# Token stage of an audio tower: the norm arithmetic on GpSimd split into three chains and the passes put in another order

## The diff under test

The chain of 28 instructions becomes three chains on GpSimd: group norms (11), latent scales (8) and layer norm (8). In each, the reciprocal root starts from GpSimd's power operation with one Newton step behind it, where it was an integer seed with three steps. The pipeline is four passes deep: the first GELU, the depthwise taps and the pointwise product of a clip lie in the pass after its convolution, the second GELU and the layer norm in the next, the projections in the third and the latent norms in the fourth. Within a pass the first GELU comes ahead of the second copy pair of the convolution's output on ScalarE. TensorE's order ends with the pointwise product; the latents' transposes come behind conv 3, the first half of the projection ahead of it. The input's float16 halves are made two passes ahead, not one, and the tail passes keep their chains on GpSimd.

```diff
+def rsqrt_by_power(pool, link, y, v, power, t):
+
+    link(pool.tensor_tensor(y, v, power, ALU.pow))
+    link(pool.tensor_tensor(t, y, y, ALU.mult))
+    link(pool.tensor_tensor(t, t, v, ALU.mult))
+    link(pool.tensor_scalar(t, t, -0.5, 1.5, ALU.mult, ALU.add))
+    link(pool.tensor_tensor(y, y, t, ALU.mult))
+
...
-    GELU1, DW, GELU2, HID, PROJ, NORM = 1, 2, 3, 4, 5, 6
+    AHEAD, MID, HID, PROJ, TAIL = -2, 1, 2, 3, 4
...
-        GN_STEPS, LN_STEPS, NORM_STEPS = 23, 25, 28
+        GN_STEPS, LN_STEPS, RMS_STEPS = 11, 8, 8
...
-        def norms(eng, i, passed=None, between={}):
...
                 act.activation(keep[f"{n}_h"][:, at], raw[n][:, at], ACT.Copy, scale=scales[n]
                                ).then_inc(w_hi[n], 1)
+            def x_high(b, p):
+                act.wait_ge(x_loaded, b * 32 + 32)
+                need(act, conv_done, b * 4 - 4, 4 * B)
...
-                    need(act, conv_done, i * 4, 4 * B)
-                    act.activation(x_h[1 - p][:, :], x_f[:, :], ACT.Copy).then_inc(x_hi, 1)
                 if isinstance(i, int) and i == 0:
                     weights_high("pw")
                 if isinstance(i, int) and i == 2:
                     act.wait_ge(w_loaded["consts"], 16)
                     act.activation(keep["ident_h"][:, :], ident, ACT.Copy).then_inc(ident_done, 1)
                 if ok(0):
+                    copy_y1(i, p, 0)
+                if isinstance(i, int) and i == 0:
+                    x_high(1, 1)
+                if ok(PROJ):
+                    hidden_high(i - PROJ, 0)
+                if ok(0):
                     copy_y1(i, p, 1)
                 if ok(PROJ):
                     hidden_high(i - PROJ, 1)
+                if ok(MID):
+                    act.wait_ge(gn_step, i * GN_STEPS)
+                    need(act, dw_step, (i - MID) * DW_TAPS, B * DW_TAPS)
+                    act.activation(g1[:, DW_PAD:DW_PAD + T], y1[1 - p][:, :], ACT.Gelu, bias=c12[:, 1:2],
+                                   scale=c12[:, 0:1]).then_inc(gelu1_done, 1)
                 if ok(0):
                     copy_y1(i, p, 2)
...
+                if ok(HID):
+                    b = i - HID
+                    act.wait_ge(gn_step, i * GN_STEPS)
                     for hf in range(2):
                         act.activation(resid[:, bass.ds(b * D + hf * CHUNK, CHUNK)], pw_ps[hf][:, :],
                                        ACT.Gelu, bias=c12[:, 3:4], scale=c12[:, 2:3]).then_inc(gelu2_done, 1)
...
+                if ok(TAIL):
+                    b = i - TAIL
+                    act.wait_ge(kn_done, b + 1)
+                    act.activation(keep["kc_h"][:, bass.ds(b * P, P)], k_n[:, :], ACT.Copy, scale=KC_S
+                                   ).then_inc(kc_hi, 1)
+                if ok(0):
+                    copy_y1(i, p, 3)
+                if ok(TAIL):
+                    b = i - TAIL
                     act.wait_ge(tail1_done, b + 1)
                     act.activation(keep["qct_h"][:, :, bass.ds(b * P, P)],
                                    turn_ps[:, 0:QR].rearrange("p (k n) -> p k n", k=QT),
                                    ACT.Copy, scale=QC_S).then_inc(t1_hi, 1)
                     act.activation(keep["kct_h"][:, bass.ds(b * P, P)], turn_ps[:, QR:QR + P],
                                    ACT.Copy, scale=KC_S).then_inc(t1_hi, 1)
-                    act.activation(keep["kc_h"][:, bass.ds(b * P, P)], k_n[:, :], ACT.Copy, scale=KC_S
-                                   ).then_inc(kc_hi, 1)
+                if ok(MID):
+                    b = i - MID
+                    act.wait_ge(dw_step, b * DW_TAPS + DW_TAPS)
+                    need(act, pw_done, b * 2, 2 * B)
+                    act.activation(dw_h[:, :], dw[:, :], ACT.Copy, scale=DW_S).then_inc(dw_hi, 1)
+                if ok(AHEAD) and (not isinstance(i, int) or i != -1):
+                    x_high(i - AHEAD, p)
                 if ok(HID):
                     b = i - HID
-                    act.wait_ge(norm_step, (i - 1) * NORM_STEPS + LN_STEPS)
+                    act.wait_ge(ln_step, b * LN_STEPS + LN_STEPS)
                     need(act, ht_done, b * 2, 2 * B)
-                    act.activation(hid[:, :], resid[:, bass.ds(b * D, D)], ACT.Identity, bias=c3[:, 1:2],
-                                   scale=c3[:, 0:1]).then_inc(hid_done, 1)
+                    act.activation(hid[:, :], resid[:, bass.ds(b * D, D)], ACT.Identity, bias=lc[:, 0:1],
+                                   scale=ly[:, 0:1]).then_inc(hid_done, 1)
+                if ok(TAIL):
+                    b = i - TAIL
+                    act.wait_ge(tail2_done, b + 1)
+                    act.activation(keep["kr_h"][:, bass.ds(b * P, P)], turn_ps[:, 0:P], ACT.Copy,
+                                   scale=KR_S * UN).then_inc(t2_hi, 1)
                 if ok(PROJ):
                     b = i - PROJ
                     act.wait_ge(proj_done, b + 1)
-                    need(act, norm_step, i * NORM_STEPS, (LAST + NORM) * NORM_STEPS)
+                    need(act, rms_step, b * RMS_STEPS, B * RMS_STEPS)
                     need(act, ss_done, b * 2, 2 * B)
                     act.activation(junk[:, :], q_ps[:, 0:QR], ACT.Square, scale=UN * QR ** -0.5,
                                    accum_out=ss[:, 0:1]).then_inc(ss_done, 1)
                     act.wait_ge(ss_done, b * 2 + 1)
                     act.activation(junk[:, 0:KVR], kv_ps[:, 0:KVR], ACT.Square, scale=UN * KVR ** -0.5,
                                    accum_out=ss[:, 1:2]).then_inc(ss_done, 1)
...
             weights_high("wc")
-            act.wait_ge(zeroed, 5)
-            pipeline(act, body, -1, lags, NORM)
+            act.wait_ge(zeroed, ZEROED)
+            pipeline(act, body, AHEAD, lags, TAIL)
         @block.gpsimd
         def _(pool):
...
             pool.memset(g1[:, DW_PAD + T:], 0.0).then_inc(zeroed, 1)
             pool.memset(st[:, :], 1.0).then_inc(zeroed, 1)
-            pool.memset(st3[:, :], 1.0).then_inc(zeroed, 1)
-            pool.memset(ss[:, :], 1.0).then_inc(zeroed, 1)
+            pool.memset(half[:, :], -0.5).then_inc(zeroed, 1)
+            pool.memset(keep["mean_mat"][:, :], 1.0 / P).then_inc(zeroed, 1)
+
+            def x_low(b, p):
+                wait_apart(pool, pool_passed, (x_hi, b + 1))
+                pool.tensor_tensor(x_l[p][:, :], x_f[:, :], x_h[p][:, :], ALU.subtract).then_inc(x_lo, 1)
+
+            def group_norms(i):
+                waits = [(s_copied, i)]
+                if not isinstance(i, int) or i >= 2:
+                    waits.append((gelu1_done, i - MID if not isinstance(i, int) else min(i - MID, B)))
+                if not isinstance(i, int) or i >= 3:
+                    waits.append((gelu2_done, i * 2 - 2 * HID))
+                wait_apart(pool, pool_passed, *waits)
+                link = Chain(pool, gn_step, i - 1, GN_STEPS, pool_passed)
+                mean, sq = s[:, 0:4:2], s[:, 1:4:2]
+                link(pool.tensor_tensor(msq[:, :], mean, mean, ALU.mult))
+                link(pool.tensor_tensor(msq[:, :], sq, msq[:, :], ALU.subtract))
+                link(pool.tensor_scalar(gv[:, :], msq[:, :], 0.0, GN_EPS * GN_SCALE ** 2, ALU.max, ALU.add))
+                rsqrt_by_power(pool, link, gy[:, :], gv[:, :], half[:, :], gt[:, :])
+                scale, bias = c12[:, 0:4:2], c12[:, 1:4:2]
+                link(pool.tensor_tensor(scale, gy[:, :], params[:, GN1:GN1 + 4:2], ALU.mult))
+                link(pool.tensor_tensor(msq[:, :], mean, scale, ALU.mult))
+                link(pool.tensor_tensor(bias, params[:, GN1 + 1:GN1 + 4:2], msq[:, :], ALU.subtract))
+                assert link.n == GN_STEPS
+
+            def latent_scales(b):
+                waits = [(ss_done, b * 2 + 2)]
+                if not isinstance(b, int) or b >= 1:
+                    waits.append((rinv_done, b))
+                wait_apart(pool, pool_passed, *waits)
+                link = Chain(pool, rms_step, b, RMS_STEPS, pool_passed)
+                link(pool.tensor_scalar(rv[:, :], ss[:, :], 1e-30, None, ALU.max))
+                rsqrt_by_power(pool, link, ry[:, :], rv[:, :], half[:, :], rt[:, :])
+                link(pool.tensor_tensor(nrm[:, :], rv[:, :], ry[:, :], ALU.mult))
+                link(pool.tensor_scalar(nrm[:, :], nrm[:, :], LN_S * AW_S, RMS_EPS * LN_S * AW_S,
+                                        ALU.mult, ALU.add))
+                assert link.n == RMS_STEPS
+
+            def layer_norm(b):
+                waits = [(bn3_step, b * 3 + 3)]
+                if not isinstance(b, int) or b >= 1:
+                    waits.append((hid_done, b))
+                wait_apart(pool, pool_passed, *waits)
+                link = Chain(pool, ln_step, b, LN_STEPS, pool_passed)
+                link(pool.tensor_scalar(lv[:, :], st3[:, 1:2], LN_EPS, None, ALU.add))
+                rsqrt_by_power(pool, link, ly[:, :], lv[:, :], half[:, 0:1], lt[:, :])
```

(195 more changed lines are left out.)

74 lines of the change are left out of this document (6 added, 68 removed).

## The program it belongs to

```python
x = inputs["x"]                                     # (16, 64, 2048)
h = conv1d(x, conv_in_w, stride=1, pad=3)           # 64 -> 128 channels, 7 taps
h = gelu(groupnorm1(h, gn1_w, gn1_b))               # mean and variance over a whole clip
h = conv1d(h, dw_w, stride=2, pad=2, groups=128) + dw_b[None, :, None]   # 5 taps
h = conv1d(h, pw_w)                                 # 128 x 128, pointwise
h = gelu(groupnorm1(h, gn2_w, gn2_b))               # (16, 128, 1024), kept as the residual

n = layernorm(h)                                    # start of the attention layer
q_c = rmsnorm(n @ w_qa, g_qa)                       # 384 wide
kv = n @ w_kva
k_c = rmsnorm(kv[..., :128], g_kva)
k_rope = rotary(kv[..., 128:])                      # 64 wide
...
h = h + attention(q_c, k_c, k_rope)
h = h + ffn(layernorm(h))
```

## The kernel as it stood

| what | value |
|---|---|
| time, median of 3 runs | 2289.25 us (2289.16 to 2292.49) |
| profiled execution, span | 2284.6 us |
| TensorE busy | 2044.3 us (89%) |
| VectorE busy | 1380.6 us (60%) |
| ScalarE busy | 841.8 us (37%) |
| GpSimd busy | 327.2 us (14%) |
| 300 to 360 us, busy of 60 us: TensorE, VectorE, ScalarE, GpSimd | 44.78, 40.19, 24.89, 27.21 us |

### One profiled run, no edit

The page is one execution under the profiler, slowest core; times in us unless marked ns, Lnnn a source line. Parts: engine busy times, 40 slices in busy tenths (PEclk is TensorE's granted clock), DMA queues, the critical chain, the costliest instruction groups (busy, mean ns, idle before and its releaser), DMA issues. The chain is left out here.

```text
span 2284.6 us, 44575 instructions
## 1 busy us (share of the span) xinstructions
PE 2044.3 (89%) x12980; PEld 1177.2 (52%) x12980; DVE 1380.6 (60%) x2951; ACT 841.8 (37%) x2212; POOL 327.2 (14%) x773
## 2 busy tenths in 40 slices
PE   5577777666999999999999999999999999869888
PEld 2244444444555555555555555555555555534444
DVE  3566667665666666666666666666666666555453
ACT  3344444423433334334433443334334433321111
POOL 3654444410000000000000000000000000043331
PEclk9888888778999999999999999999999999989999
DMA  4121111001000000000000000000000000020000
GB/s 128 37 49 29 34 37 37 34 1 67 18 18 17 33 17 17 17 33 17 17 18 32 17 17 33 17 17 17 33 17 17 1 1 0 1 112 37 28 37 37
DMA packets 11977, 65.18 MB, mean 29 GB/s; under 512 B 1681, under 2 KB 1937, under 8 KB 9745
## 3 DMA queue, kind: packets, MB, share of 16 engines
q1 hardware_dynamic: 11920, 64.47, 9.0%
HBM read 56.07 MB, written 8.39 MB: 28 GB/s over the span
## 5 line engine op out<-in xcount | busy, mean ns | idle before, releaser
L1111 PE MATMUL out_ps<-m_h,ot_h 128*128 (+1 forms) x1024 | 388.5, 379 | 6.6 <-DVE ot_l L908 1.7
L1112 PE MATMUL out_ps<-m_l,ot_h 128*128 (+1 forms) x1024 | 388.1, 379 | 0.0
L1113 PE MATMUL out_ps<-m_h,ot_l 128*128 (+1 forms) x1024 | 388.1, 379 | 0.0
L958 DVE SCALAR_TENSOR_TENSOR resid<-out_ps,resid 128x512 f32 (+1 forms) x256 | 176.7, 690 | 202.6 <-PE out_ps L1113 201.9
L882 ACT ACTIVATE prob<-s_ps,nmx 128x128 f32<-128x128 f32 x512 | 180.8, 365 | 219.6 <-DVE nmx L978 219.6
L829 ACT ACTIVATE pt_h<-pt_ps 128x512 f16<-128x512 f32 x128 | 76.4, 597 | 445.7 <-PE pt_ps L1144 445.7
L1282 POOL TENSOR_SCALAR fv<-fst 128x1 f32<-128x1 f32 x16 | 3.4, 214 | 1527.8 <-DVE fst L1318 1526.5
L908 DVE SCALAR_TENSOR_TENSOR qp_l<-qp_ps,qp_h 128x512 f16<-128x512 f32 (+1 forms) x126 | 87.2, 692 | 164.7 <-ACT qp_h L829 164.7
L1111 PEld LDWEIGHTS out_ps<-m_h,ot_h 128*128 128x128 f16 x1024 | 100.1, 98 | 124.4 <-issue 14.5
L1113 PEld LDWEIGHTS out_ps<-m_h,ot_l 128*128 128x128 f16 x1024 | 100.2, 98 | 117.0
L1112 PEld LDWEIGHTS out_ps<-m_l,ot_h 128*128 128x128 f16 x1024 | 100.0, 98 | 106.8
(11 more groups left out here) (267 smaller groups left out, 4623.5 us busy)
## 6 DMA issues: line engine op xcount, KB each, us to landing
wide<-heads_in SPq DMA_DIRECT2D x32, 928.0 KB, 4.6
wide<-x_in SPq DMA_DIRECT2D x32, 512.0 KB, 6.2
tower_out<-result SPq DMA_DIRECT2D x16, 512.0 KB, 2.6
stage<-wb_in SPq DMA_DIRECT2D x8, 512.0 KB, 8.1
resid<-wqk_in SPq DMA_DIRECT2D x1, 2304.0 KB, 11.5
raw_ha<-ha_in SPq DMA_DIRECT2D x1, 544.0 KB, 3.5
bias<-bias_in SPq DMA_DIRECT2D x1, 512.0 KB, 8.3
raw_lb<-lb_in SPq DMA_DIRECT2D x1, 512.0 KB, 13.6
```

The source lines that it names most:

```text
L958: dve.scalar_tensor_tensor(out=resid[:, at], in0=out_ps[hf][:, :], scalar=1.0 / (O_S * M_S), in1=resid[:, at], op0=ALU.mult, op1=ALU.add). ...
L1111: pe.matmul(out_ps[hf][:, :], ot_h[:, h, :], m_h[:, at], start=h == 0, stop=False)
L1112: pe.matmul(out_ps[hf][:, :], ot_h[:, h, :], m_l[:, at], start=False, stop=False)
L1113: last = pe.matmul(out_ps[hf][:, :], ot_l[:, h, :], m_h[:, at], start=False, stop=h == HEADS - 1)
```

## On the chip

Faster: a run takes 2.3% less time than it did.

The changed kernel takes 2237.14 us (median; 2235.58 to 2238.83) against 2289.2 us: a ratio of 0.9772, 95% interval [0.9758, 0.9786]. The time lies in the range that was forecast. The profiled spans are 2236.1 and 2284.6 us. The first product of the attention part starts at 497.72 us, where it started at 545.53 us, so 47.8 us of the 48.5 us are the token stage's.

The account below looks back on a forecast made before the run. The prediction took a ring of waits, with no engine full, to bound the steady token passes. Shorter passes (44 us) and two fewer (28 us) give 72 us: 2289 - 72 = 2217 us, between 2183 and 2252; faster 0.91.

Parts of the forecast that it names:

- shorter passes: Token stage's steady loop: 12 full passes, each 3.7 us shorter than 29.7 us, give 44 us.
- two passes less: End of the token stage: pipeline two passes shallower, last passes 13.9 us apart, so 28 us saved.
- the norm chain's length: GpSimd's norm chain: links of 0.20 us, gaps of 0.18 us; eleven links are 4.2 us, largely covered by conv(1).
- a pass is a ring of waits and no engine is full: Steady token passes: norm chain, latent scaling, pointwise product and statistics stand in series; a pass takes 29.7 us.
- The ring's size: New steady pass: 7.5 us to GELU's end, 10 taps, 3 to `dw_l`, 5.5 pointwise and conv(0): 26 us.
- The rival that GpSimd's power: Norm chains: a power taking 6 us, not 0.2, makes passes about 35 us, time about 2330 us; slower overall 0.06.
- The rival that the input's low half: Low half on GpSimd meets VectorE's `dw_l`; pass stays near 29 us, time about 2253 us; no separate chance given.

## Review

### Why the prediction was right in its total and wrong in its parts

The forecast was 2217 us, in a range of 2183 to 2252, and faster; the kernel took 2237.14 us, 52 us less than before. The sum was 44 us from shorter passes and 28 us from two passes less; the runs gave 5.0 and 41.5 us. That the total still fell into the range is in part luck: one term was 39 us too large and the other 13.5 us too small.

**The main cause of the gain is the shorter norm chain,** the row of small dependent GpSimd instructions (links) that computes the scales of the norms. With the power and one Newton step put into the kernel before, in its old order and depth, it took 2228.3 us, 59 us less than the 2287.3 us of the kernel before in the runs beside it, and 8.8 us under the whole change. With the integer seed and three Newton steps put back into the changed kernel it took 2338.2 us, 101 us more. The rest of the change (three chains, GELU in mid-pass, four passes deep, late pointwise product) cost 51 us without the power and 9 us with it. The prediction took the norm chain's length for one of several gains, and gave the gain to the order; that step failed. Before, the chain stood whole between the statistics and TensorE's transposes, 14.4 us of a 29.7 us pass. With the power it was 11.3 us and the pass 26.5 us: 3.1 us of chain were 3.2 us of pass.

**That a pass is a ring of waits and no engine is full: right.** In six steady passes of the changed kernel (195.82 to 359.60 us) TensorE is busy 83% of the time, VectorE 64%, GpSimd 54% and ScalarE 47%. Three runs show the ring. Eight links more in each chain made the changed pass 32.5 us where it was 27.3. TensorE's pointwise product put ahead of half the projection made it 30.7 us, with the same work. And the shorter chain alone took 3.2 us from the pass of the kernel before.

**The ring's size: 26 us estimated, 27.3 measured.** The parts up to `dw_l` came out as estimated (7.7, 9.2 and 3.5 us against 7.5, 10 and 3). The pointwise product and conv 0 were put at 5.5 us and take 6.9. That is the term of the ring that was too small. TensorE has stood idle for 3.3 and 1.1 us just ahead of them, and the granted clock is 0.50 during the pointwise product, 0.60 on average in conv 0 and 1.00 in the stretch behind it; conv 0 takes 4.3 us where a later conv takes 2.6. In the changed kernel's busy times (us, PE busy and count, granted clock, DMA share, GB/s):

```profile
270.80:273.30 2.50, 2.50 (x6) 0.50 0.00 0
273.30:277.60 4.30, 4.30 (x13) 0.60 0.39 101
278.20:285.00 6.80, 6.80 (x39) 1.00 0.33 71
```

0.50 is the lower of TensorE's two levels, 1.2 GHz, and 1.00 the upper, 2.4 GHz: it was 1.00 up to 269.3 us, fell at the two waits (0.72 on average from 269.3 to 270.8 us) and was back at the upper level behind conv 0. The pointwise product ran at 0.50 in six passes in a row. The Trainium skill's page "TensorE: Matmul & The Clock Gate", section "HAM oscillation — how this bites in real kernels", describes that loss, paid again in each turn of a loop whose waits (there for transfers) stop the matmuls; the rows here agree. In the kernel before, half the projection stood between the two products, and conv 0 took 2.6 us there (293.54 to 296.14 us). The estimate gave the pair about what it would take with conv 0 at that speed, and missed that in the new order conv 0 too falls into the slow stretch.

**Twelve passes, each 3.7 us shorter, 44 us: wrong.** The steady passes became 2.4 us shorter, the kernel before has nine of them and not twelve, and that gave 21.8 us. The early passes became longer, and all 16 passes with taps together gave 5.0 us (435.75 to 430.76). The step that failed was to price every pass as a steady one and to leave out the beginning. The first pass with taps takes 38.25 us where it took 23.97. Of these 14.3 us, 8.3 come of ScalarE's wait of 7.7 us for clip 2's load and GpSimd's split of it, 4.1 us, both ahead of the first norms: with that split moved behind them the pass takes 29.98 us and the kernel 2229.4. The cause of the other 6.0 us stays open. Of the next three passes two are about as long as they were (23.8 and 23.5 us against 22.6 and 24.4), and the third already takes the steady 27.2 us where it took 24.3; why was not tried. In the old order with the power these four passes took 20 to 22 us each.

**Two passes less, 28 us: too small.** They gave 22.9 and 18.6 us. The prediction took both for late passes of 13.9 us; one of them is the whole pass that lay between a clip's norms and its taps. Against the old, deep order with the power in it, the longer ring of the shallow order gives this back: there the pass less and the shorter tail are worth 20.0 + 17.3 us, and the 16 passes with taps take 430.76 us where the deep order takes 384.01, 46.8 us more.

**The rival that GpSimd's power, which the kernel before does not use, could take 6 us and make the kernel slower: no.** In the changed kernel's tile view (nanoseconds: least, median, most):

```profile
L124 POOL TENSOR_TENSOR gy<-gv,half x17: 707/726/727, 44.2 to 461.4; 128x2 f32<-128x2 f32 x17
```

It is half a microsecond more than another link, and with it two Newton steps go, eight links of 0.38 us with their gaps.

**The rival that the input's low half, 3.8 us on GpSimd, would hold up VectorE's `dw_l`: it did not.** GpSimd starts it at 270.72 us, just as `dw_l` ends (269.45 + 1.21), and `dw_l` takes at most 1.23 us. The delay goes the other way: the layer norm's last link, beside `dw_l`, takes 1.17 us (269.58 to 270.75), and ScalarE's `hid` waits 0.9 us a pass for it. The low half no longer meets `diag` either, which takes 0.29 us where it took 3.25. The first two lines are of the kernel before, the third is of the changed kernel's tile view:

```profile
281.84 3.82 POOL L402 TENSOR_TENSOR x_l<-wide 128x2054 f16<-128x2054 f32 x1
...
282.49 3.25 DVE L487 TENSOR_SCALAR diag<-consts,rinv 128x128 f32<-128x128 f32 x1 [0.32 <-DVE rinv L482]
```

```profile
L496 DVE TENSOR_SCALAR diag<-consts,rinv x16: 286/287/291, 125.3 to 492.3; 128x128 f32<-128x128 f32 x16
```

The Trainium skill's page "SBUF — State Buffer", section "Who interferes with whom", says that VectorE and GpSimd share one pair of ports, that a VectorE instruction in a two-port mode contends for it, which `tensor_scalar` can enter, and that the one that starts first holds it to its end while the other blocks. The rows agree: `diag` starts 0.65 us behind the low half and ends 0.08 us behind it. In the kernel before with the power alone `diag` still takes 3252 ns in the median, so it cannot be what made that kernel fast.

What stays open: how much of the 9 us that the rest of the change costs beside the power could be won back by both together, a deep order with its first passes and a shallow end. That was not tried. Nor was the old order with the low half started behind `diag`: there `diag` and its 3.25 us still stand between the norm chain and TensorE's transposes, on the ring.

### What to carry to other kernels

When no engine is full in a loop (here 41 to 75% busy from 300 to 360 us of the kernel before), follow one pass from a recurring instruction to its next start and add up the waits; what is in that ring counts in full, and a small chain of dependent instructions of 0.2 us with gaps of 0.18 us can be the largest piece of it. Before a pipeline is made shallower, price all its passes: here two passes less gave 41.5 us, and with the short chain in both, the order that has norm, GELU, taps and product in one pass took 46.8 us more in the 16 passes with taps than the old one. Try the parts of a large rewrite alone: the power with two Newton steps fewer, put into the old order, was worth more than the whole.

### What was not expected of the hardware

GpSimd's power cost 0.73 us on two columns in the changed kernel and 1.20 us on five with the power put into the kernel before, in the median of 17 each, so it grows with the width where the other links stay near 0.20 us. Links of GpSimd's chain took up to six times as long while a tap ran on VectorE: with taps from 291.94 to 294.55 us, the layer norm's first link took 1.03 us and its power 1.48 us, where the shortest such power took 0.58 us.

```profile
292.29 1.03 POOL L398 TENSOR_SCALAR lv<-st 128x1 f32<-128x1 f32 x1 [4.21 <-DVE st L552]
293.50 1.48 POOL L124 TENSOR_TENSOR ly<-lv,half 128x1 f32<-128x1 f32 x1 [0.18 <-POOL lv L398]
```

A stretched link ends about when the tap beside it does: with a tap on VectorE from 286.35 to 287.63 us, GpSimd's `nrm`, else 0.20 us, ran from 286.55 to 287.69 us. So the length of a chain depends on what VectorE does beside it. In the kernel before, eight links less are 3.0 us, and the power on five columns takes 1.0 us more than the seed, which leaves 2.0 us; the chain became 3.1 us shorter. In the passes compared, four of its links beside the taps took 1.10 to 1.29 us, and with the power three (the power itself not counted), each about 1 us over its usual length, so one stretched link less is most of the rest.
